# Six tiles of scaled products transposed by DMA as pairs of 16-bit rows, with doubled down weights

## The chip, the cores and the metric

The kernel runs on one core of a Trainium2 chip. The metric is the device time of one execution in microseconds. Five engines work side by side: TensorE (PE in the profile; PEld is its weight load), VectorE (DVE), ScalarE (ACT), GpSimd (POOL) and SyncE (SP), which issues most DMAs. Each engine runs its own list in order, and semaphores tie the lists together.

## What is computed

x is (4, 256, 256), a context is (4, 64, 256), all fp32. First a 16-head attention of the normalised x over the context (keys and values are the context itself, with a causal mask) is added to x. Then comes a feed-forward block with 1024 hidden columns whose weights are rounded to -1, 0 and 1 and whose activations are rounded to 8 bits per row:

```python
x = x + mha(layernorm(x), ctx, ctx)
n = layernorm(x)
h = silu(bit_linear(n, w_gate)) * bit_linear(n, w_up)
h = ln_weight * h * rsqrt(mean(h * h) + 1e-6)
out = x + bit_linear(h, w_down)
# bit_linear: rows of x to integers of -128..127 by 127 / max|row|, w to -1, 0, 1 by 1 / mean|w|, then x @ w.T
```

The mask is such that the first 192 rows of every batch see each key masked alike, so their attention is the mean of the context; only the last 64 rows of each batch need scores.

## The kernel before

Everything stays in on-chip memory. The 1024 rows are eight tiles of 128 rows: tiles 0 to 3 are rows 0 to 127 of each batch, tiles 4 and 5 rows 128 to 191 of two batches each, and tiles 6 and 7 the rows with real attention. Tiles are normalised and quantised in four groups of two (A to D).

A stage at the start loads inputs and weights, takes the weights' mean magnitudes (abs_sum on ScalarE, mean on TensorE, weight_scale on VectorE), rounds the weights (scale_weight, round_weight) and transposes them on TensorE (w_fill) with evictions (weight_t). Beside it run the scores (scores, soften, centre, exp).

Then each tile t passes these steps, with the engine and the line of the instruction:

- project(GATE, t) and project(UP, t), TensorE, L1086: four matmuls of 512 columns each.
- silu(t), ScalarE, L542, and hidden(t), VectorE, L777: the product us.
- square(t), ScalarE, L551: the sum of squares of us. weigh_h(t), GpSimd, L388: us times ln_weight gives hw (of tile 7 half is done on VectorE, weigh_last, L830).
- rms(t), GpSimd, L402, L405 and L407: scale, power, floor. largest(t), VectorE, L785: the row's maximum. denominator, invert and down_factor (L792, L797, L802) are small VectorE steps.
- scale_h(t), ScalarE, L570: hw times a row's factor plus a large constant, so that the low 16 bits of each fp32 hold the rounded integer as an fp16 number (offset 1536). The result is hr. For tile 7 half is done by scale_last on VectorE (L838).
- h_fill(t), TensorE, L1096: eight transposes of the low halves into a bank of a two-bank ring. h_out(t), ScalarE (L559, tiles 0, 1, 4, 6) or VectorE (L811, tiles 2, 3, 5, 7): eviction, taking the offset off.
- down(t), TensorE, L1113: eight matmuls of 256 columns with the rounded w_down. finish(t), VectorE, L821: scaling and adding of the residual. A store per tile by SyncE (L286, L290), for tiles 4 to 7 a second one by ScalarE (L577).

All rings are fixed: us and hw have three buffers, hr and n_ht two, the accumulators acc_ps two. The order on each engine is written out by hand as a list of calls; FILLS is the order in which the ring's banks are filled. TensorE's last calls are dummy products (warm, L939) that nothing waits for.

## Time and profile before

| | us |
|---|---|
| median of 3 runs | 72.61 (72.59 to 73.22) |
| the profiled execution | 72.42 |
| its span, first to last instruction | 70.7 |
| granted TensorE clock, mean | 1.00 of full speed |
| busy: TensorE 56.0, ScalarE 55.5, VectorE 53.3, GpSimd 49.9 | share of the span 79, 79, 75, 71% |

The span lies inside the execution; 1.7 us of the 72.42 lie around it. All rows below are of this one execution, with times from the span's start.

### The profile page before, as it was taken

To read this page: it belongs to the slowest core of one execution; us is meant where nothing else is said; L and a number is where in the kernel's file an instruction comes from. 1 tells how busy PE (TensorE), PEld (TensorE's weight loads), DVE (VectorE), ACT (ScalarE), POOL (GpSimd) and SP (SyncE) were. 2 spreads that over 40 slices of the span, in tenths; PEclk is the share of its full clock that TensorE was granted. 3 is DMA by queue.
4 is the path that set the end of the run, shared out by engine and by line. 5 is a ranking of instruction groups with operands and counts; after the bars stand their busy time and mean duration, and the time that the engine had idled before them with its cause. 6 is when DMAs were issued, how large, how long until landed. Compare 5 with 4: busy or idle time off the path is not lost. (4 is left out here: it accounts for less than half of the span.)

```text
span 70.7 us, 1399 instructions
## 1 busy us (share of the span) xinstructions
PE 56.0 (79%) x437; PEld 31.3 (44%) x437; DVE 53.3 (75%) x125; ACT 55.5 (79%) x83; POOL 49.9 (71%) x91
## 2 busy tenths in 40 slices
PE   3998658695999998989897598398399987668670
PEld 1315132441644673554157454066256363456530
DVE  1002385999799959965699999899799999896620
ACT  0713918979998999999999999999999599956000
POOL 4883500699998388999978998889996977940000
DMA  0599999999400000000000000000202020023323
GB/s 0 152 262 276 343 349 351 323 336 415 169 0 0 0 0 0 9 0 0 0 14 0 0 0 0 0 0 0 74 0 83 0 74 0 0 74 72 83 67 74
DMA packets 5414, 6.37 MB, mean 90 GB/s; under 512 B 416, under 2 KB 5024, under 8 KB 5408
## 3 DMA queue, kind: packets, MB, share of 16 engines
q1 hardware_dynamic: 4672, 5.64, 25.7%
q10 hardware_dynamic: 736, 0.66, 3.8%
q8 instruction: 3, 0.05, 0.3%
q14 instruction: 3, 0.02, 0.1%
HBM read 5.24 MB, written 1.05 MB: 89 GB/s over the span
## 5 line engine op out<-in xcount | busy, mean ns | idle before, releaser
L1086 PE MATMUL wide<-w_t,n_xt 128*128 128x512 bf16 x64 | 16.4, 380 | 3.7 <-DVE us L777 1.5
L388 POOL TENSOR_TENSOR hw<-us,lnw 128x1024 f32<-128x1024 f32 (+1 forms) x8 | 17.7, 2223 | 0.0
L777 DVE SCALAR_TENSOR_TENSOR us<-wide,inv_s,sg 128x1024 f32<-128x1024 f32 x8 | 10.3, 1282 | 1.7 <-ACT sg L542 1.7
L1086 PEld LDWEIGHTS wide<-w_t,n_xt 128*128 128x128 bf16 x64 | 5.3, 97 | 11.4 <-DVE us L777 3.1
L785 DVE TENSOR_REDUCE hmax<-hw 128x1 f32<-128x1024 f32 x8 | 9.7, 1209 | 0.4 <-POOL hw L388 0.4
L570 ACT ACTIVATE hr<-hw,rec 128x1024 f32<-128x1024 f32 (+1 forms) x8 | 8.8, 1101 | 0.8 <-DVE rec L797 0.8
L1113 PE MATMUL acc<-w_t,n_ht 128*128 128x256 bf16 x64 | 8.1, 272 | 1.2 <-ACT n_ht L559 0.6
L542 ACT ACTIVATE sg<-wide,cg 128x1024 f32<-128x1024 f32 x8 | 9.0, 1126 | 0.1
L551 ACT ACTIVATE junk<-us 128x1024 f32<-128x1024 f32 x8 | 8.5, 1072 | 0.0
L939 PE MATMUL wide<-zeros 128*128 128x512 bf16 x19 | 6.5, 498 | 1.2 <-DVE zeros L668 1.2
L1113 PEld LDWEIGHTS acc<-w_t,n_ht 128*128 128x128 bf16 x64 | 5.9, 97 | 3.2 <-issue 1.4
L1096 PE MATMUL ring<-ident,hr 128*128 128x128 f16 x64 | 4.9, 219 | 2.3 <-ACT hr L570 2.3
L349 POOL TENSOR_SCALAR vpe<-mv 128x2 f32<-128x2 f32 x5 | 1.0, 192 | 6.9 <-DVE mv L666 6.8
L1096 PEld LDWEIGHTS ring<-ident,hr 128*128 128x128 f16 x64 | 3.9, 97 | 4.2 <-issue 3.7
L483 ACT ACTIVATE junk<-wraw 128x1024 f32<-128x1024 f32 x5 | 5.2, 1048 | 0.0
L378 POOL TENSOR_SCALAR wtern<-wraw 128x1024 bf16<-128x1024 f32 x5 | 5.2, 1043 | 0.1
L364 POOL TENSOR_SCALAR xn<-ys,negmean,rstd 128x256 f32<-128x256 f32 x8 | 4.8, 604 | 0.4
L821 DVE SCALAR_TENSOR_TENSOR xs<-acc,cd,ys 128x256 f32<-128x256 f32 x8 | 3.8, 479 | 1.4 <-PE acc L1113 1.4
L405 POOL TENSOR_TENSOR den<-msq,half 128x1 f32<-128x1 f32 x8 | 4.3, 540 | 0.7
L559 ACT ACTIVATE n_ht<-ring 128x1024 bf16<-128x1024 f16 x4 | 4.1, 1022 | 0.8 <-PE ring L1096 0.8
L461 ACT ACTIVATE k_bd<-ring,lane 128x512 f32<-128x512 f32 x4 | 2.4, 687 | 2.7 <-PE ring L949 2.7
L454 ACT ACT_TABLE_LOAD x2 | 2.6, 1283 | 2.2 <-issue 2.2
(105 smaller groups left out, 116.8 us busy)
## 6 DMA issues: line engine op xcount, KB each, us to landing
wraw<-in_L_ffn_w_gate_dram SPq DMA_DIRECT2D x2, 512.0 KB, 7.1
wraw<-in_L_ffn_w_up_dram SPq DMA_DIRECT2D x2, 512.0 KB, 9.2
wraw<-in_L_ffn_w_down_dram SPq DMA_DIRECT2D x2, 512.0 KB, 8.0
xs<-in_x_dram SPq DMA_DIRECT2D x1, 512.0 KB, 5.6
lnw<-in_L_ffn_ln_weight_dram SPq DMA_DIRECT2D x1, 512.0 KB, 9.1
out_dram<-xs SPq DMA_DIRECT2D x4, 128.0 KB, 1.7
xs<-in_x_dram SPq DMA_DIRECT2D x3, 128.0 KB, 7.3
ctxs<-in_ctx_dram ACTq DMA_DIRECT2D x1, 256.0 KB, 3.6
```

Source lines behind the costliest of these rows:

```text
L378: pool.tensor_scalar(wtern[m][:, n * k:n * (k + 1)], wraw[m][:, n * k:n * (k + 1)], 1.0, -MAGIC, ALU.mult, ALU.add).then_inc(wt_ready, 1)
L388: pool.tensor_tensor(hw[:, t % 3, 0:n], us[:, t % 3, 0:n], lnw[:, 0:n], ALU.mult).then_inc(hw_ready, 1)
L483: act.activation(junk[:, k, 0:n], wraw[m][:, n * k:n * (k + 1)], ACT.Abs, accum_out=absum[:, 2 * m + k:2 * m + k + 1]).then_inc(abs_ready, 1)
L542: act.activation(sg[:, k % 2, :], gate_ps[:, :], ACT.Silu, scale=cg[:, k:k + 1]).then_inc(silu_ready, 1)
L551: act.activation(junk[:, t % 2, :], us[:, t % 3, :], ACT.Square, accum_out=sumsq[:, t:t + 1]).then_inc(sq_ready, 1)
L570: act.activation(hr[:, t % 2, 0:n], hw[:, t % 3, 0:n], ACT.Copy, bias=MAGIC16, scale=rec2[:, t, 0:1]).then_inc(hr_ready, 1)
L777: dve.scalar_tensor_tensor(us[:, t % 3, :], up_ps[:, :], inv_s[:, t:t + 1], sg[:, t % 2, :], ALU.mult, ALU.mult).then_inc(us_ready, 1)
L785: dve.tensor_reduce(hmax[:, t:t + 1], hw[:, t % 3, :], AX.X, ALU.max, apply_absolute_value=True).then_inc(hmax_ready, 1)
L939: pe.matmul(y_ps[1], zeros[:, 0:P], zeros[:, :], start=True, stop=True)
L1086: last = pe.matmul(ps[:, 512 * j:512 * (j + 1)], n_xt[:, t, h, :], w_t[m][:, h, 512 * j:512 * (j + 1)], start=(h == 0), stop=(h == HH - 1))
L1096: last = pe.transpose(dst[:, P * c:P * (c + 1)], low16(hr[:, t % 2, P * c:P * (c + 1)]), ident16[:, :])
L1113: last = pe.matmul(acc_ps[t % 2][:, 0:D], n_ht[:, t % 2, c, :], w_t[DOWN][:, c, :], start=(c == 0), stop=(c == C - 1))
```

## The change

Tiles 0 to 5 are no longer transposed on TensorE. Each fp32 word of hr is taken as two fp16 numbers, and one DMA (transpose_h, issued by SyncE) transposes all 2048 of them per row into h_two: sixteen blocks of 128 by 128. An even partition of a block then holds low halves (1792 plus the integer), an odd one high halves (always 14.0, the high half of 2^23 as fp16). The down weights are doubled to match: w_two has each weight row twice, as it is on even partitions and times -1792/14 on odd ones, so that the offset cancels in the sum. down(t) has sixteen matmuls in fp16 for these tiles. w_two is put together by four DMAs (spread_weight) after a VectorE instruction (negate_weight) has made the scaled copy. h_fill and h_out stay for tiles 6 and 7. hr gets three buffers, and scale_h waits for the DMA transpose that read its buffer.

The root mean square is folded: a 1025th column of us holds the epsilon's share, square(t) squares 1025 columns with a scale, and rms(t) is one power. quantise_rows does its two row factors in one instruction. Finally the order of all five lists changes.

The diff, cut to its core:

```diff
-OFFSET16 = 1536.0
-MAGIC16 = MAGIC + 0x6600
+OFFSET16 = 1792.0
+MAGIC16 = 2.0**23 + 0x6700
+HIGH16 = 14.0
...
+    FLOOR = QUANT_EPS / (QMAX * I**0.5)
...
+    LINE = T - 2
...
-        w_t = [sb(f"w_t{m}", [P, HH, I] if m < DOWN else [P, C, D], BF16) for m in range(3)]
+        w_t = [sb(f"w_t{m}", [P, HH, I] if m < DOWN else [P, C, D], BF16 if m < DOWN else F16) for m in range(3)]
+        w_neg = sb("w_neg", [P, C, D], F16)
+        w_two = sb("w_two", [P, 2 * C, D], F16)
...
-        hr = sb("hr", [P, 2, I])
-        n_ht = sb("n_ht", [P, 2, C, P], BF16)
+        hr = sb("hr", [P, 3, I])
+        h_two = sb("h_two", [P, 3, 2 * C, P], F16)
+        n_ht = sb("n_ht", [P, 2, C, P], F16)
...
-            n_out = 0
-            for t in range(T):
+            def spread_weight(sign):
+
+                if sign > 0:
+                    sp.wait_ge(wTd_ready, 3)
+                    sp.wait_ge(wTa_ready, 3)
+                else:
+                    sp.wait_ge(wneg_ready, 1)
+                for h in range(2):
+                    sp.dma_start(w_two[(sign < 0):P:2, h::2, :],
+                                 (w_t[DOWN] if sign > 0 else w_neg)[64 * h:64 * h + 64, :, :]).then_inc(s_two, 16)
+
+            def transpose_h(t):
+
+                sp.wait_ge(hr_ready, t + 1)
+                if t >= 3:
+                    sp.wait_ge(down_ps, t - 2)
+                sp.dma_start_transpose(h_two[:, t % 3, :, :], hr[:, t % 3, :].bitcast(F16)).then_inc(s_ht[t % 3], 16)
+
+            def store(t):
+
                 sp.wait_ge(o_ready, t + 1)
                 if t < B:
                     sp.dma_start(out[t, 0:P, :], xs[:, t, :]).then_inc(s_out, 16)
-                    n_out += 1
                 else:
                     row, pr = (128, t - 4) if t < NLN else (192, t - 6)
                     sp.dma_start(out[2 * pr, row:row + 64, :], xs[0:64, t, :]).then_inc(s_out, 16)
-                    n_out += 1
-            sp.wait_ge(s_out, 16 * n_out)
+
+            spread_weight(1)
+            spread_weight(-1)
+            transpose_h(0)
+            transpose_h(1)
+            transpose_h(2)
+            transpose_h(3)
+            store(0)
+            transpose_h(4)
+            transpose_h(5)
+            store(1)
+            store(2)
+            store(3)
+            store(4)
+            store(5)
+            store(6)
+            store(7)
+            sp.wait_ge(s_out, 16 * T)
...
-                pool.tensor_scalar(up_sq[:, :], wmean[:, UP:UP + 1], wmean[:, UP:UP + 1], 1.0 / I,
-                                   ALU.mult, ALU.mult).then_inc(upc_ready, 1)
-                pool.tensor_scalar(up_floor[:, :], wscale[:, UP:UP + 1], QUANT_EPS / QMAX, 0.0,
+                pool.tensor_scalar(us[:, :, I], wscale[:, UP:UP + 1].broadcast_to([P, 3]), (RMS_EPS * I)**0.5, 0.0,
                                    ALU.mult, ALU.add).then_inc(upc_ready, 1)
 
             def rms(t):
 
-                pool.wait_ge(upc_ready, 2)
                 pool.wait_ge(sq_ready, t + 1)
-                pool.tensor_scalar(msq[:, t:t + 1], sumsq[:, t:t + 1], up_sq[:, 0:1], RMS_EPS,
-                                   ALU.mult, ALU.add).then_inc(rms_step, 1)
-                pool.wait_ge(rms_step, t + 1)
-                pool.tensor_tensor(den2[:, t, 1:2], msq[:, t:t + 1], half[:, 0:1], ALU.pow).then_inc(rms_ready, 1)
-                pool.wait_ge(rms_ready, 2 * t + 1)
-                pool.tensor_scalar(floor_h[:, t:t + 1], den2[:, t, 1:2], up_floor[:, 0:1], 0.0,
-                                   ALU.mult, ALU.add).then_inc(rms_ready, 1)
+                pool.tensor_tensor(den2[:, t, 1:2], sumsq[:, t:t + 1], half[:, 0:1], ALU.pow).then_inc(rms_ready, 1)
...
+                act.wait_ge(upc_ready, 1)
                 if t >= 2:
                     act.wait_ge(sq_ready, t - 1)
-                act.activation(junk[:, t % 2, :], us[:, t % 3, :], ACT.Square,
+                act.activation(junk[:, t % 2, 0:I + 1], us[:, t % 3, 0:I + 1], ACT.Square, scale=FLOOR,
                                accum_out=sumsq[:, t:t + 1]).then_inc(sq_ready, 1)
...
-                if t >= 2:
-                    act.wait_ge(down_ps, t - 1)
...
-                if t >= 2:
-                    filled(act, f"h{t - 2}")
-                act.activation(hr[:, t % 2, 0:n], hw[:, t % 3, 0:n], ACT.Copy, bias=MAGIC16,
+                if t >= 3:
+                    act.wait_ge(s_ht[t % 3], 16 * (t // 3))
+                act.activation(hr[:, t % 3, 0:n], hw[:, t % 3, 0:n], ACT.Copy, bias=MAGIC16,
                                scale=rec2[:, t, 0:1]).then_inc(hr_ready, 1)
...
-                    dve.tensor_scalar(up_down[:, 0:1], wmean[:, DOWN:DOWN + 1], wmean[:, UP:UP + 1], None,
-                                      ALU.mult).then_inc(updown_ready, 1)
+                    dve.tensor_scalar(down_c[:, 0:1], wmean[:, DOWN:DOWN + 1], FLOOR * I**0.5, None,
+                                      ALU.mult).then_inc(downc_ready, 1)
...
+            def negate_weight():
+
+                dve.wait_ge(wTd_ready, 3)
+                dve.wait_ge(wTa_ready, 3)
+                dve.tensor_scalar(w_neg[:, :, :].rearrange("p c h -> p (c h)"),
+                                  w_t[DOWN][:, :, :].rearrange("p c h -> p (c h)"), -OFFSET16 / HIGH16, None,
+                                  ALU.mult).then_inc(wneg_ready, 1)
...
-                for t in range(a, a + n):
-                    dve.tensor_scalar(inv_s[:, t:t + 1], amax[:, t:t + 1], QUANT_EPS, 1.0 / QMAX, ALU.max,
-                                      ALU.mult).then_inc(inv_ready, 1)
-                dve.wait_ge(inv_ready, a + n)
+                dve.tensor_scalar(inv_s[:, r], amax[:, r], QUANT_EPS, 1.0 / QMAX, ALU.max, ALU.mult).then_inc(inv_ready, 1)
+                dve.wait_ge(inv_ready, g + 1)
...
-                dve.wait_ge(rms_ready, 2 * t + 2)
+                dve.wait_ge(rms_ready, t + 1)
                 dve.wait_ge(hmax_ready, t + 1)
-                dve.tensor_scalar(den2[:, t, 0:1], hmax[:, t:t + 1], 1.0 / QMAX, floor_h[:, t:t + 1],
+                dve.tensor_scalar(den2[:, t, 0:1], hmax[:, t:t + 1], 1.0 / QMAX, den2[:, t, 1:2],
...
-                filled(dve, f"h{t - 2}")
-                dve.tensor_scalar(hr[:, t % 2, I // 2:I], hw[:, t % 3, I // 2:I], rec2[:, t, 0:1], MAGIC16,
+                dve.wait_ge(s_ht[t % 3], 16 * (t // 3))
+                dve.tensor_scalar(hr[:, t % 3, I // 2:I], hw[:, t % 3, I // 2:I], rec2[:, t, 0:1], MAGIC16,
...
             def down(t):
 
                 if t < 2:
-                    pe.wait_ge(wTd_ready, 3)
-                    pe.wait_ge(wTa_ready, 3)
                     pe.wait_ge(yq_ready, t + 1)
                 else:
                     pe.wait_ge(o_ready, t - 1)
-                reader, count = READ[f"h{t}"][0]
-                pe.wait_ge(reader, count)
-                for c in range(C):
-                    if t == T - 1 and c == C // 2:
-                        pe.wait_ge(reader, count + 1)
-                    last = pe.matmul(acc_ps[t % 2][:, 0:D], n_ht[:, t % 2, c, :], w_t[DOWN][:, c, :],
-                                     start=(c == 0), stop=(c == C - 1))
+                if t < LINE:
+                    pe.wait_ge(s_two, 64)
+                    pe.wait_ge(s_ht[t % 3], 16 * (t // 3 + 1))
+                    for c in range(2 * C):
+                        last = pe.matmul(acc_ps[t % 2][:, 0:D], h_two[:, t % 3, c, :], w_two[:, c, :],
+                                         start=(c == 0), stop=(c == 2 * C - 1))
+                else:
+                    pe.wait_ge(wTd_ready, 3)
+                    pe.wait_ge(wTa_ready, 3)
+                    for c in range(C):
+                        if t < T - 1 and c == 0:
+                            pe.wait_ge(nhta_ready, 1)
+                        elif t == T - 1 and c % (C // 2) == 0:
+                            pe.wait_ge(nhtd_ready, 1 + c // (C // 2))
+                        last = pe.matmul(acc_ps[t % 2][:, 0:D], n_ht[:, t % 2, c, :], w_t[DOWN][:, c, :],
+                                         start=(c == 0), stop=(c == C - 1))
                 last.then_inc(down_ps, 1)
```

The lists of calls after the change:

```
SyncE (behind the loads): spread_weight(1); spread_weight(-1); transpose_h(0); transpose_h(1); transpose_h(2); transpose_h(3); store(0);
transpose_h(4); transpose_h(5); store(1); store(2); store(3); store(4); store(5); store(6); store(7)

GpSimd: spread_values(0); spread_values(1); rows_rstd(0, 0, PAIRS); round_weight(GATE, 1); round_weight(GATE, 0);
rows_rstd(1, PAIRS, 2); normalise(0); scale_rows(0); round_weight(UP, 1); round_weight(UP, 0); rows_rstd(2,
PAIRS + 2, 2); normalise(1); up_factors(); rows_rstd(3, PAIRS + 4, 2); scale_rows(1); normalise(2);
weigh_h(0); rms(0); weigh_h(1); round_weight(DOWN, 1); weigh_h(2); rms(1); rms(2); rows_rstd(4, PAIRS + 6, 2);
normalise(3); weigh_h(3); rms(3); weigh_h(4); rms(4); weigh_h(5); rms(5); weigh_h(6); rms(6); weigh_h(7);
rms(7)

ScalarE: load_table(ACT.Exp, 0); keys_out(); abs_sum(GATE, 1); queries_out(); abs_sum(UP, 0); scale_weight(GATE);
abs_sum(UP, 1); y_out(0); exp(0); abs_sum(DOWN, 0); abs_sum(DOWN, 1); y_out(1); exp(1); exp(2);
scale_weight(UP); row_factors(0); y_out(2); weight_t(GATE); exp(3); load_table(ACT.Silu, 1); weight_t(UP);
silu(0); row_factors(1); scale_weight(DOWN); silu(1); square(0); p_out(0); p_out(1); silu(2); p_out(2);
p_out(3); scale_rows(2); silu(3); round_weight(); row_factors(2); square(1); rows_t(2); square(2); scale_h(0);
weight_t(DOWN); silu(4); scale_h(1); square(3); silu(5); scale_rows(3); row_factors(3); rows_t(3); square(4);
scale_h(2); silu(6); scale_h(3); square(5); silu(7); scale_h(4); square(6); scale_h(5); scale_h(6); square(7);
h_out(6); scale_h(7); store_odd(4); store_odd(5); store_odd(6); store_odd(7)

VectorE: query_stats(); queries(); abs_first(); weight_scale(GATE); scale_weight(GATE); soften(0); soften(1);
tile_stats(0); soften(2); weight_scale(UP); scale_weight(UP); quantise_rows(0); weight_t(GATE); soften(3);
tile_stats(2); tile_stats(4); rows_t(0); weight_t(UP); quantise_rows(1); weight_scale(DOWN); hidden(0);
rows_t(1); scale_weight(DOWN); hidden(1); quantise_rows(2); largest(0); hidden(2); denominator(0); largest(1);
hidden(3); invert(0); attend(); pair_stats(); denominator(1); largest(2); weight_t(DOWN); invert(1);
negate_weight(); hidden(4); quantise_rows(3); down_factor(0); denominator(2); largest(3); invert(2);
hidden(5); down_factor(1); denominator(3); invert(3); largest(4); denominator(4); down_factor(2); hidden(6);
invert(4); down_factor(3); largest(5); finish(0); denominator(5); invert(5); hidden(7); finish(1);
down_factor(4); largest(6); denominator(6); invert(6); down_factor(5); finish(2); weigh_last(); finish(3);
largest(7); denominator(7); down_factor(6); invert(7); down_factor(7); scale_last(); finish(4); finish(5);
h_out(7); finish(6); finish(7)

TensorE: warm(WARM[0], zeros_ready, 1); keys_t(); context_means(0); queries_t(); context_means(1); mean(GATE);
scores(0); add_rows(0); scores(1); centre(0); mean(UP); centre(1); add_rows(1); w_fill(GATE, 0); centre(2);
pair_means(); w_fill(GATE, 1); x_fill(0); centre(3); w_fill(UP, 0); w_fill(UP, 1); project(GATE, 0);
mean(DOWN); project(UP, 0); project(GATE, 1); x_fill(1); p_fill(0); project(UP, 1); p_fill(1); project(GATE,
2); p_fill(2); project(UP, 2); p_fill(3); project(GATE, 3); weigh(0); project(UP, 3); weigh(1); x_fill(2);
w_fill(DOWN, 0); w_fill(DOWN, 1); project(GATE, 4); project(UP, 4); project(GATE, 5); project(UP, 5);
x_fill(3); project(GATE, 6); project(UP, 6); down(0); project(GATE, 7); project(UP, 7); down(1); down(2);
down(3); h_fill(6); down(4); down(5); h_fill(7); down(6); down(7); warm(5, silu_ready, T); warm(5, silu_ready,
T)
```

## Rows read from the trace of the kernel before

**Rows 1.** The page, parts 1 and 2: busy time, and forty slices of 1.77 us
```profile
PE 56.0 (79%) x437; PEld 31.3 (44%) x437; DVE 53.3 (75%) x125; ACT 55.5 (79%) x83; POOL 49.9 (71%) x91
...
ACT  0713918979998999999999999999999599956000
POOL 4883500699998388999978998889996977940000
...
GB/s 0 152 262 276 343 349 351 323 336 415 169 0 0 0 0 0 9 0 0 0 14 0 0 0 0 0 0 0 74 0 83 0 74 0 0 74 72 83 67 74
```

**Rows 2.** The chain of waits, its end: start us, us, what
```profile
61.37 1.05 ACT hr L570
...
66.45 1.03 PE acc L1113 x8
```

**Rows 3.** Timeline of ScalarE: start us, us, engine and line, operation
```profile
26.84 1.10 ACT L542 ACTIVATE sg<-wide,cg 128x1024 f32<-128x1024 f32 x1
...
54.28 1.11 ACT L542 ACTIVATE sg<-wide,cg 128x1024 f32<-128x1024 f32 x1
```

**Rows 4.** Timeline of GpSimd: first and last weigh_h
```profile
30.98 4.68 POOL L388 TENSOR_TENSOR hw<-us,lnw 128x1024 f32<-128x1024 f32 x2
...
60.27 1.27 POOL L388 TENSOR_TENSOR hw<-us,lnw 128x512 f32<-128x512 f32 x1
```

**Rows 5.** Timeline of VectorE: first hidden, largest(2), last hidden, last finish
```profile
28.14 1.28 DVE L777 SCALAR_TENSOR_TENSOR us<-wide,inv_s,sg 128x1024 f32<-128x1024 f32 x1
...
42.87 1.19 DVE L785 TENSOR_REDUCE hmax<-hw 128x1 f32<-128x1024 f32 x1
...
57.17 1.28 DVE L777 SCALAR_TENSOR_TENSOR us<-wide,inv_s,sg 128x1024 f32<-128x1024 f32 x1
...
67.52 0.48 DVE L821 SCALAR_TENSOR_TENSOR xs<-acc,cd,ys 128x256 f32<-128x256 f32 x1 [0.89 <-PE acc L1113]
```

**Rows 6.** Groups by line and form: count, busy us, mean ns, idle before
```profile
L388 POOL TENSOR_TENSOR hw<-us,lnw 128x1024 f32<-128x1024 f32 x7 | 16.4, 2359 | 0.0
...
L777 DVE SCALAR_TENSOR_TENSOR us<-wide,inv_s,sg 128x1024 f32<-128x1024 f32 x8 | 10.3, 1282 | 1.7 <-ACT sg L542 1.7
L785 DVE TENSOR_REDUCE hmax<-hw 128x1 f32<-128x1024 f32 x8 | 9.7, 1209 | 0.4 <-POOL hw L388 0.4
L542 ACT ACTIVATE sg<-wide,cg 128x1024 f32<-128x1024 f32 x8 | 9.0, 1126 | 0.1
...
L1113 PE MATMUL acc<-w_t,n_ht 128*128 128x256 bf16 x64 | 8.1, 272 | 1.2 <-ACT n_ht L559 0.6 <-DVE n_ht L811 0.6
L570 ACT ACTIVATE hr<-hw,rec 128x1024 f32<-128x1024 f32 x7 | 8.1, 1156 | 0.8 <-DVE rec L797 0.8
...
L405 POOL TENSOR_TENSOR den<-msq,half 128x1 f32<-128x1 f32 x8 | 4.3, 540 | 0.7
L559 ACT ACTIVATE n_ht<-ring 128x1024 bf16<-128x1024 f16 x4 | 4.1, 1022 | 0.8 <-PE ring L1096 0.8
...
L407 POOL TENSOR_SCALAR floor_h<-den,up_floor 128x1 f32<-128x1 f32 x8 | 2.6, 328 | 0.8
...
L715 DVE TENSOR_SCALAR wraw<-wraw,wscale 128x1024 f32<-128x1024 f32 x3 | 2.4, 795 | 0.1
...
L402 POOL TENSOR_SCALAR msq<-sumsq,up_sq 128x1 f32<-128x1 f32 x8 | 2.1, 264 | 1.5 <-ACT junk L551 0.9
```

**Rows 7.** Timeline of TensorE: down(0) and (1); project(UP, 7)
```profile
46.76 1.91 PE L1113 MATMUL acc<-w_t,n_ht 128*128 128x256 bf16 x16
...
55.24 1.04 PE L1086 MATMUL wide<-w_t,n_xt 128*128 128x512 bf16 x4
```

**Rows 8.** DMA queues, and issues with KB each and us to landing
```profile
q1 hardware_dynamic: 4672, 5.64, 25.7%
...
xs<-in_x_dram SPq DMA_DIRECT2D x1, 512.0 KB, 5.6
...
out_dram<-xs SPq DMA_DIRECT2D x4, 128.0 KB, 1.7
```

259 lines of the change are left out of this document (121 added, 138 removed).

## The prediction, made before the changed kernel ran

> **What bounds the kernel now.** I read the page first [rows 1]. The 70.7 us span starts with some 12 us of loads; from the tenth slice on ScalarE is at nine tenths nearly everywhere until slice 35 and GpSimd almost as often, and the DMA engines idle from 20 us to the stores. No engine bounds alone: three chained engines (ScalarE, GpSimd, VectorE) each have about one tile's work per tile. The chain of waits [rows 2] says what releases the end: ScalarE's square and scale_h, then transposes, evictions and down products of the last tiles. ScalarE has hardly a gap from silu(0) at 26.84 to silu(7) at 54.28 [rows 3]. GpSimd starts weigh_h(0) at 30.98 and ends its half of weigh_h(7) at 60.27 + 1.27 = 61.54 [rows 4]. VectorE runs hidden(0) at 28.14, hidden(7) at 57.17 (ends 58.45) and the last finish at 67.52, which ends at 68.0; store and close take the last 2.7 us [rows 5]. From the end of hidden(7) to the end of the span are thus 12.3 us, all dependent work of the last two tiles.
>
> **What is removed.** (1) ScalarE loses h_out(0), (1), (4) at 1.02 each [rows 6]; neighbours overlap by about 0.1 in the trace, so 0.92 each, 2.8 us. Two of the three lie ahead of silu(7). The set of its instructions ahead of silu(7) is otherwise the same. VectorE loses h_out(2), (3), (5): the gaps between starts put them at 0.6, 1.8 us in all. (2) GpSimd's rms(t) is one power instead of three instructions: 264 + 328 ns go, plus the two waits between them, and 540 ns stay [rows 6]. By starts a whole rms was about 1.3 us and becomes 0.65: 0.65 times 8 = 5 us less on GpSimd. (3) TensorE loses six h_fills of about 0.5 us.
>
> **What is added.** (4) Six down products have 16 matmuls instead of 8. Sixteen took 1.91 us together, eight 1.03 [rows 7], so each grows by about 0.9: 5.4 us against 3.0 saved, 2.4 us net. It matters where it lands. down(0) stands ahead of project(GATE, 7), and down(1) to down(5) all come behind project(UP, 7). (5) negate_weight on VectorE: 2048 16-bit elements of a row. The nearest row is 1024 fp32 elements SBUF to SBUF, 0.795 [rows 6]: the same bytes. Bounds 0.7 (a rate by bytes) and 1.6 (by elements); I take 0.75, which the VectorE time saved in (1) covers; it is 0.9 later at worst for hidden(4), which has no waiter at once, as ScalarE then has scale_h(1) and square(3). (6) Four copies of 256 KB in 512-byte pieces (2048 packets) build w_two. Packets of the present loads, mostly 1 KB, took 0.257 x 70.7 us x 16 / 4672 = 62 ns each [rows 8], and the loads reach about 350 GB/s [rows 1], 47 ns for 1 KB. A 512-byte packet is thus 24 to 62 ns, 128 of them per DMA engine 3 to 8 us; I take 4. (7) Six DMA transposes of 512 KB each. The trace has none. Bounds on the transfer: 1.5 us (512 KB at 350 GB/s) and 8 us (256-byte pieces, 2048 of them, at 62 ns over 16 engines). On top the fixed part: a 128 KB store lands 1.7 us after its issue, the 512 KB load of x lands 5.6 us after its issue [rows 8], behind up to 768 KB of context and query rows on both queues (about 2.6 us at the early 270 GB/s [rows 1]). So 512 KB take 3.0 us from issue to landing at the least and 5.6 at the most by that row, the nearest in size and queue. I take 4.4, near its middle, as the transpose will find an empty queue but must break its rows up, with 2 us of queue time for each.
>
> The Trainium skill speaks on both sides here. "Advanced Engine Details and Errata", X-Bar Transpose (TRN2), says transposing DMAs run at about 90% of copies; by that a transpose would be an estimated 1.5 us of transfer and the sum would not change. "VectorE: DVE Perf Modes", The three transpose paths, gives 1309 ns for one 128 by 128 block by DMA against 390 ns on TensorE; if the 16 blocks of a tile followed each other so, that is an estimated 21 us per tile. No row here shows either.
>
> **Walking the lists.** *Start.* The order is changed widely: queries_out behind the absolute sum of w_gate, tile_stats(0) behind soften(1), both halves of spread_values at the front, GpSimd's round_weight(UP) behind scale_rows(0), exp(2) and weight_t later. Going through the five lists with the present durations, w_gate's scale comes about 1 us earlier and the first rows of x about 3 later (GpSimd normalise(0) near 19.4), round_weight(UP, 0) ends near 24.6, the last table load near 26.2, weight_t(UP) 27.2, silu(0) begins near 27.2 (26.84 before) and hidden(0) near 28.3 (28.14). I cost the start at +0.3, with 1 us either way.
>
> *Middle.* ScalarE: silu(7) could begin at 54.28 + 0.4 - 2 x 0.92 = 52.8. GpSimd, with its shorter rms, has hw(5) near 51.2 and hw(6) near 55.0 (us(6) then sets it), where it was 57.9. It is no longer a bound. VectorE: negate_weight ends near 43.6 (largest(2) ends 44.06 in the trace [rows 5], and the stall of hidden(2) behind GpSimd and silu is mostly gone). SyncE is in order: the sign -1 copies go out behind negate_weight at 43.7 to 44.8 and transpose_h(0) behind them. The copies hold the DMA engines until 47.5, transpose 0 lands near 50.7. down(0) wants it at 50.1 (behind project(UP, 6)). So down(0) runs 50.7 to 52.5, project(GATE, 7) to 53.4, project(UP, 7) to 54.3; it ended 56.28 [rows 7]. Silu(7) waits for the former: 53.5, hidden(7) 54.7 to 55.9, against 57.17 to 58.45: 2.5 us earlier.
>
> *End.* Here TensorE takes over. From 54.3: down(1), (2), (3) 3 x 1.8 = 5.4, h_fill(6) 0.5 gives 60.2; down(4) 62.0. down(5) also wants transpose 5: hr(5) is ready near 57.6 (scale_h(5) behind square(6)), plus 4.4 = 62.0, so both meet. Then down(5) 1.8, h_fill(7) 0.5, down(6) 0.95 with h_out(7) beside it, down(7) 1.1, finish 0.5, store and close 2.7: 7.5 us, so **69.5 us of span**. VectorE and ScalarE are earlier: largest(7) stands behind finish(3), near 60.2 to 61.3, scale_last 62.6, ahead of h_fill(7) at 63.8. With the 1.7 us around the span (72.42 - 70.7) that is 71.2, and the median of the runs shown stands 0.2 above the profiled execution: **71.4 us**. The 3 to 5 us that ScalarE and GpSimd lose thus give back only 1.2: the doubled products and the wait for the last transposes take the place of the old chain.
>
> **Rivals.** *A, the transposes are wholly hidden.* Transpose 0 lands by 50.1, transpose 5 within 3.8 us, and project(UP, 7) ends at 53.7: 68.9 of span, 70.8 us; with a start 1 us better 69.8. For it: the empty queues [rows 1], stores that land in 1.7. Against it: by the row of x this is below the middle of 3.0 to 5.6.
> *B, the saving is used up.* Transposes of 5.5 us from issue to landing put down(5) at 63.1, or the new start costs 1 us: 70.6 of span, 72.5 us, no change. For it: the start order costs the x rows 3 us on paper, and down(5) has no slack in my walk.
> *C, the transpose queue decides; slower.* All six follow the weight copies in one queue, transposes 3 to 5 wait besides for down products, and scale_h(3) to (6) wait for transposes 0 to 3, so that one late transpose holds ScalarE as well. The end is 47.5 + 6R + 1.7 + 7.5 us, with R the time of one transpose in the queue. It equals the present 70.7 at R = 2.3 us (225 GB/s); from there each 0.1 us costs 0.6. At 3.4, midway by ratio between the bounds 1.5 and 8, the span is 77.1 and the time 79.0; at 8 it is over 100. For it: the present rates are of pieces of 1 KB and more, and a transpose must break its 4 KB rows up. Against it: the DMA engines have nothing else to do.
> *D, it doesn't do what it says.* The transposes could land too late for reasons of order alone: store(0), which waits for finish(0), stands ahead of transpose 4. But finish(0) comes near 54.4 by my walk and hr(4) only near 55.5, so the order costs nothing and D has no chance of its own.
>
> **Numbers.** Chances: forecast 0.42 (70.8 to 72.3), A 0.14, B 0.15, C 0.29. A measurement tells about 1% (71.9 to 73.3) from no change. Faster by over 1%: A and most of the forecast, 0.52; within: the rest of it and most of B, 0.18; slower: C and a little of B, 0.30. The forecast's own range is 70.3 to 72.4. The range given, 69.7 to 77.0, leaves out 0.05 below and about 0.14 of C above.
>
> **What would show it.** Right: h_out on ScalarE once, rms at 0.65 per tile, silu(7) near 53.5, down(0) waiting for a DMA and not for an engine, TensorE without gaps from project(UP, 7) to down(4), a transpose landing in 4 to 5 us, chain of waits with TensorE's down line and a DMA at its end. Wrong: a transpose queue busy from 45 us to the end (C), silu(0) more than 1 us off 27.2 (the start mis-sized), sixteen fp16 matmuls over 2 us, or VectorE's list (largest, finish) in the final chain in place of TensorE's.

## The result: slower, and the profile after

The changed kernel takes 82.71 us (median of 4 runs, 82.4 to 84.01) against 72.65 (72.59 to 73.22) for the kernel before: a ratio of 1.135, 95% interval 1.1257 to 1.1444. The forecast was 71.4. Ratios here leave disturbed runs out, so that they can differ a little from the quotient of two medians. The profiled execution is the slowest of the four, 84.01 us with a span of 82.3 and a mean granted clock of 0.896; the other runs have spans of 80.6 to 81.2 at 0.895 to 0.937. So about 1.3 us of what the rows below show belongs to that one execution.

From the page of the changed kernel (times of its span; its lines answer to [rows 1]):

```profile
span 82.3 us, 1368 instructions
...
PE 66.8 (81%) x432; PEld 38.5 (47%) x437; DVE 57.0 (69%) x119; ACT 53.5 (65%) x80; POOL 45.2 (55%) x74
...
PEclk9999999579999999999955579985799999956999
DMA  0899999991000000000000004999999999580243
```

ScalarE and GpSimd lost work, as intended: 55.5 to 53.5 and 49.9 to 45.2 us. The DMA engines, idle in the middle before, are now full from slice 26 to 34, and TensorE's clock, at full level throughout before, falls in four places.

VectorE and, beside it, GpSimd, from the timeline (start us, us, engine, line, operation, tile, and the idle time ahead with its releaser). They answer to [rows 5]:

```profile
30.36 1.28 DVE L805 SCALAR_TENSOR_TENSOR us<-wide,inv_s,sg 128x1024 f32<-128x1024 f32 x1 [1.14 <-PE wide L1110]
...
31.90 2.80 DVE L737 TENSOR_SCALAR wraw<-wraw,wscale 128x1024 f32<-128x1024 f32 x1
34.62 1.27 DVE L805 SCALAR_TENSOR_TENSOR us<-wide,inv_s,sg 128x1024 f32<-128x1024 f32 x1
...
36.52 1.89 DVE L760 TENSOR_SCALAR inv_s<-amax 128x2 f32<-128x2 f32 x1
...
63.06 1.28 DVE L805 SCALAR_TENSOR_TENSOR us<-wide,inv_s,sg 128x1024 f32<-128x1024 f32 x1 [0.79 <-ACT sg L568]
```

```profile
31.79 2.35 POOL L423 TENSOR_TENSOR hw<-us,lnw 128x1024 f32<-128x1024 f32 x1 [0.40 <-DVE us L805]
...
36.03 2.35 POOL L423 TENSOR_TENSOR hw<-us,lnw 128x1024 f32<-128x1024 f32 x1 [0.93 <-DVE us L805]
```

hidden(0) starts at 30.36 (28.14 before), hidden(1) at 34.62 (31.54 before): 3.1 us are lost before the DMA route does anything. Two of VectorE's instructions are far too long: scale_weight(DOWN), 2.80 us, and the row factors of two columns, 1.89 us. The same L760 takes 0.17 at its fastest, and L737 0.75 to 0.8 [rows 6]. Each starts a little behind a weigh_h of GpSimd and outlasts it: weigh_h(0) ends at 31.79 + 2.35 = 34.14 and L737 0.56 later; weigh_h(1) ends at 38.38 and L760 at 38.41. A third L760 (51.55, 0.93 us) ends 0.03 behind a weigh_h as well. hidden(7) starts at 63.06 instead of 57.17.

SyncE, which issues the copies and transposes:

```profile
49.01 1.31 SPq L292 DMA_DIRECT2D w_two<-w_t  x2
50.37 2.26 SPq L292 DMA_DIRECT2D w_two<-w_neg  x2
52.67 11.58 SPq L300 DMA_TRANSPOSE h_two<-hr  x4
64.30 0.73 SPq L306 DMA_DIRECT2D out_dram<-xs  x1
65.13 5.81 SPq L300 DMA_TRANSPOSE h_two<-hr  x2
```

SyncE's queue has next to no gap from 52.67 to 70.94. And TensorE (its rows answer to [rows 7]):

```profile
54.94 3.53 PE L1110 MATMUL wide<-w_t,n_xt 128*128 128x512 bf16 x8 [0.78 <-ACT n_xt L552]
59.05 1.91 PE L1135 MATMUL acc<-w_two,h_two 128*128 128x256 f16 x16 [0.58 <-DMA h_two<-hr]
...
62.52 3.66 PE L1135 MATMUL acc<-w_two,h_two 128*128 128x256 f16 x32
66.60 1.91 PE L1135 MATMUL acc<-w_two,h_two 128*128 128x256 f16 x16 [0.42 <-DMA h_two<-hr]
...
71.55 5.32 PE L1135 MATMUL acc<-w_two,h_two 128*128 128x256 f16 x32 [2.59 <-DMA h_two<-hr]
```

Project(UP, 7) ends at 62.7 instead of the 54.3 forecast. Behind it down(3) waits 0.42 and down(4) 2.59 us for a transpose; down(4) and down(5) run partly at the lower level of the clock (32 matmuls in 5.32 us instead of the 3.66 of down(1) and down(2)). The chain of waits of the changed kernel has both transposes in it (start, us, what):

```profile
31.98 0.52 DVE wraw L737
32.51 2.11 issue
...
36.52 1.90 DVE inv_s L760
...
52.67 6.25 DMA h_two<-hr
59.05 1.91 PE acc L1135 x16
...
65.13 6.28 DMA h_two<-hr
71.55 5.32 PE acc L1135 x32
```

These two transposes, 0 and 4, take 6.25 and 6.28 us from issue to landing, not 4.4; the six lie between 4.4 and 6.3. So two things had to be told apart: a late start with VectorE's stalls, and the DMA route itself.

### The profile page after: what moved, and what is told of

The parts are those of the page before. It is cut to its first block, busy times and chain, and to the rows that moved or that the text cites. A ratio compares the mean times of both kernels' runs of the same rounds, so it can differ in the third digit from the quotient of the medians.

```text
span 82.3 us, 1368 instructions
## 1 busy us (share of the span) xinstructions
PE 66.8 (81%) x432; PEld 38.5 (47%) x437; DVE 57.0 (69%) x119; ACT 53.5 (65%) x80; POOL 45.2 (55%) x74
## 4 chain that ended last, share of the span: by engine, by line
PE 40%; DMA 25%; DVE 14%; issue 9%; ACT 7%; SPq 3%; ACTq 0%; DVEq 0%
DMA h_two<-hr 15%; DMA wraw<-in_L_ffn_w_gate_dram 10%; PE acc L1135 9%; DVE us L805 6%; PE wide L1110 5%; PE wide L997 3%; DVE inv_s L760 3%; PE wide L963 3%; PE ring L1061 2%; PE acc L1018 2%; PE acc L1087 2%; PE wide L1018 2%; PE acc L1145 2%; PE wide L1008 2%; ACT junk L578 2%
## 5 line engine op out<-in xcount | busy, mean ns | idle before, releaser
L1110 PE MATMUL wide<-w_t,n_xt 128*128 128x512 bf16 x60 | 18.2, 435 | 5.7 <-DVE us L805 3.2
L1135 PE MATMUL acc<-w_two,h_two 128*128 128x256 f16 x96 | 12.8, 296 | 3.6 <-DMA h_two<-hr 3.6
L1135 PEld LDWEIGHTS acc<-w_two,h_two 128*128 128x128 f16 x96 | 10.0, 106 | 7.0 <-issue 4.9
L1110 PEld LDWEIGHTS wide<-w_t,n_xt 128*128 128x128 bf16 x64 | 6.3, 108 | 13.4 <-issue 4.8
L434 POOL TENSOR_TENSOR den<-sumsq,half 128x1 f32<-128x1 f32 x8 | 4.8, 598 | 8.4 <-ACT junk L578 8.4
L578 ACT ACTIVATE junk<-us 128x1025 f32<-128x1025 f32 x8 | 8.4, 1049 | 0.0
L1061 PEld LDWEIGHTS ring<-identb,wtern 128*128 128x128 bf16 x48 | 3.5, 114 | 1.9 <-issue 1.0
L737 DVE TENSOR_SCALAR wraw<-wraw,wscale 128x1024 f32<-128x1024 f32 x3 | 4.3, 1435 | 0.1
L1061 PE MATMUL ring<-identb,wtern 128*128 128x128 bf16 x48 | 4.2, 251 | 0.0
L963 PEld LDWEIGHTS wide<-zeros 128*128 128x128 bf16 x19 | 2.2, 119 | 4.1 <-issue 1.9
```

The source lines that it names most:

```text
L578: act.activation(junk[:, t % 2, 0:I + 1], us[:, t % 3, 0:I + 1], ACT.Square, scale=FLOOR, accum_out=sumsq[:, t:t + 1]).then_inc(sq_ready, 1)
L963: pe.matmul(y_ps[1], zeros[:, 0:P], zeros[:, :], start=True, stop=True)
L1061: last = pe.transpose(dst[:, P * j:P * (j + 1)], wtern[m][:, at:at + P], identb[:, :])
L1110: last = pe.matmul(ps[:, 512 * j:512 * (j + 1)], n_xt[:, t, h, :], w_t[m][:, h, 512 * j:512 * (j + 1)], start=(h == 0), stop=(h == HH - 1))
L1135: last = pe.matmul(acc_ps[t % 2][:, 0:D], h_two[:, t % 3, c, :], w_two[:, c, :], start=(c == 0), stop=(c == 2 * C - 1))
```

## The experiments

Fourteen kernels were run. The first theory was that the stalls of VectorE cost most of it; the rivals were the new order of the start, TensorE's clock and the transposes. Each result is the median, with its range and, where it could be had, the ratio to the kernel before with its 95% interval.

### Taking the stalls away: e1, e2, e3

e1 writes the two row factors with two one-column instructions, as the kernel before does:

```diff
-dve.tensor_scalar(inv_s[:, r], amax[:, r], QUANT_EPS, 1.0 / QMAX, ALU.max, ALU.mult).then_inc(inv_ready, 1)
+for t in range(a, a + n):
+    dve.tensor_scalar(inv_s[:, t:t + 1], amax[:, t:t + 1], QUANT_EPS, 1.0 / QMAX, ALU.max, ALU.mult).then_inc(inv_ready, 1)
```

e2 moves VectorE's call of scale_weight(DOWN) ahead of hidden(0), e3 does both.

> The changed kernel with one edit undone: quantise_rows forms its two row factors by two one-column instructions again. Theory (port): the two-column form waits on VectorE while GpSimd runs weigh_h or normalise (1.89 us at 36.52, 0.93 at 51.55, against 0.15 for a one-column one), and it stands on the path through scale_rows, so all four pairs take 0.3 us or less and the time falls by 1.5 to 2.5 us, to about 80.5. Rival (clock): the lost time is TensorE's half-speed stretches and the stall is covered by them; the instruction gets short and the time stays within 0.5 us of 82.4.

> The changed kernel with scale_weight(DOWN) on VectorE moved ahead of hidden(0), where VectorE is idle and GpSimd runs no weigh_h. Port theory: it takes 0.75 to 1.3 us in place of 2.80, hidden(1) starts 2 to 2.7 us earlier, the time falls by 1.5 to 2.5 us. Rival (clock or the transpose queue sets the end): hidden(1) is earlier and the end moves by less than 0.5 us.

> Both edits of the two runs before. Port theory: the stalls add up, 3 to 4.5 us less than the changed kernel, about 78.5; the weight copies go out near 45 instead of 49. Rival: under 1 us less, and the end is set by the queue of transposes and TensorE's clock alone.

Measured: e1 82.08 us (81.73 to 82.34), ratio 1.1267 (1.121 to 1.1323): the factors take 0.15 each, L737 still 2.80, and 0.6 us come back where 1.5 to 2.5 had been expected, near the rival's bound of 0.5. e2 has a median of 81.68, but its runs spread from 77.34 to 83.33 at clocks of 0.874 to 0.958, so it decides nothing alone; in its profile L737 takes 0.93. e3 78.90 (77.86 to 80.44), ratio 1.072 (1.065 to 1.0791): 3.8 us back by the medians, 4.6 by the ratios. With both stalls away 5 to 6 us stay. The stalls are real and are not the whole.

### The fold alone, and the DMA route in the old order: e4, e5

e4 is the kernel before with nothing but the folded root mean square:

```diff
-pool.tensor_scalar(msq[:, t:t + 1], sumsq[:, t:t + 1], up_sq[:, 0:1], RMS_EPS, ALU.mult, ALU.add).then_inc(rms_step, 1)
...
-pool.tensor_tensor(den2[:, t, 1:2], msq[:, t:t + 1], half[:, 0:1], ALU.pow).then_inc(rms_ready, 1)
...
-pool.tensor_scalar(floor_h[:, t:t + 1], den2[:, t, 1:2], up_floor[:, 0:1], 0.0, ALU.mult, ALU.add).then_inc(rms_ready, 1)
+pool.tensor_tensor(den2[:, t, 1:2], sumsq[:, t:t + 1], half[:, 0:1], ALU.pow).then_inc(rms_ready, 1)
```

e5 puts the DMA route on it (LINE = T - 2, the copies, transpose_h, the sixteen matmuls) and keeps the order of the kernel before up to tile 5.

> The kernel before with one part of the change alone: the folded root mean square (1025th column of us, rms as one power), all orders, transposes and factors as before. My prediction's step 2: GpSimd loses 0.65 us per tile and is near a bound in the kernel before, so 0.5 to 2 us faster, 71.5. Rival: ScalarE bounds anyway and it is within 0.4 us of 72.6. A third: the fold costs (a two-input instruction or a longer square), then above 73.

> Transposes by DMA, doubled weights and the folded rms, in the order of the kernel before up to tile 5 (row factors by one-column instructions); the last calls as in the changed kernel. Against the fold alone (72.17) this prices the DMA route. Theory (the route costs by itself: copies, six transposes of 2 to 2.5 us in the queue, late down(0), doubled products behind the last project): 75 to 77.5, so 3 to 5 us of the 10 are the route's. Rival (the 10 us are all start order, port stalls and clock, the route is neutral as I forecast): 71 to 73.

Measured: e4 **72.17 us** (72.0 to 72.23), ratio 0.9911 (0.9877 to 0.9945). It is faster than both kernels, by under 1% against the kernel before, and the best version found. From its page:

```profile
PE 54.7 (78%) x431; PEld 31.4 (45%) x437; DVE 53.7 (76%) x125; ACT 55.5 (79%) x83; POOL 44.9 (64%) x74
...
L400 POOL TENSOR_TENSOR den<-sumsq,half 128x1 f32<-128x1 f32 x8 | 4.3, 543 | 4.0 <-ACT junk L544 3.3
```

GpSimd is 5.0 us less busy than in [rows 1], and that is worth 0.5 us, the low end of the 0.5 to 2 that had been expected: ScalarE, at 55.5 as before, takes over.

e5 took 80.48 us (79.65 to 81.92), ratio 1.104 (1.0936 to 1.1144), outside both ranges that had been expected for it. There negate_weight was caught by the same stall (the timelines of VectorE, then of GpSimd, of this kernel):

```profile
46.68 2.37 DVE L748 TENSOR_SCALAR w_neg<-w_t 128x2048 f16<-128x2048 f16 x1
```

```profile
46.16 2.34 POOL L421 TENSOR_TENSOR hw<-us,lnw 128x1024 f32<-128x1024 f32 x1
```

The copies of w_neg went out at 49.08 and transpose 0 at 50.39 (44.49 and 46.70 in e6 below, so the stall of 1.7 us is only part of it), and a scale_h on ScalarE waited 3.86 us for a transpose. So an order that suits the TensorE route doesn't suit the DMA route, and this kernel doesn't yet give the route's own price.

### The start: e6, e7

e6 is e3 with each engine's calls up to hidden(0) put back into the order of the kernel before; e7 is the mirror, e4 with the changed kernel's calls up to hidden(0). In short, for VectorE:

```diff
 # e6, from the changed order to the old
+tile_stats(0)
+soften(0)
...
-soften(0)
...
-tile_stats(0)
-soften(2)
+quantise_rows(0)
...
-quantise_rows(0)
+soften(2)
```

> The changed kernel with both stalls gone and, on all four engines, the calls of the kernel before up to hidden(0). Theory (the new start costs 2 to 3 us by late x rows and a TensorE clock that falls while it waits): hidden(0) starts near 28.2 instead of 31.6, the time falls from 78.1 to about 75.5, and no half-speed slice before 20 us. Rival (the end is set by the transposes alone): hidden(0) earlier, the time within 0.7 us of 78.1.

> The reverse: transposes on TensorE as before, the folded rms, and the changed kernel's calls up to hidden(0) (scale_weight(DOWN) ahead of it). Theory (start order costs): 2 to 3 us over the fold alone, 74.2 to 75.2, with a half-speed stretch between 10 and 18 us. Rival (the later stages absorb it): below 73.

Measured: e6 76.81 us (76.68 to 77.2), ratio 1.0579 (1.0493 to 1.0664), 2.1 better than e3 by the medians, 1.0 by the ratios, with hidden(0) at 28.34. That lies between the two expectations. e7 75.42 (73.67 to 75.88) at clocks of 0.93 to 0.976: the new start costs at least 1.5 us (73.67 against 72.17) where nothing of the DMA route is present. e7's page shows the lower level in slices 7 to 10, some 11 to 18 us into the span:

```profile
PEclk9999995556999999999999999999999999999999
```

### Does TensorE's clock carry it? e8, e14

e8 adds dummy products of 512 columns to e3 (8 ahead of mean(GATE), up to 8 ahead of x_fill(3), up to 9 ahead of down(4)), which nothing waits for, and e14 adds eight to e7's start, 4 ahead of queries_t and 4 ahead of mean(GATE):

```diff
+def warm_up(n):
+    for _ in range(n):
+        pe.matmul(up_ps[:, 512:1024], zeros[:, 0:P], zeros[:, :], start=True, stop=True)
```

> The kernel of e3_both with dummy matmuls of TensorE in its three long idle places: 8 before mean(GATE), 8 before x_fill(3), 9 before down(4). Nothing reads them. Clock theory: the granted clock is 1.00 in all slices and the time falls by 1.5 to 3 us from 78.1 to 75 to 76.6, with hidden(0) 1 us or more earlier. Rival (half speed lies only where TensorE has slack, or the dummies themselves delay it): within 0.6 us, or slower.

> e7_new_start (75.4, clock 0.93 to 0.98) with eight dummy matmuls of TensorE, four before queries_t and four before mean(GATE), which nothing reads. No DMA transposes here. Clock theory: the half-speed stretch between 10 and 18 us goes, the spread of 73.7 to 75.9 closes at its lower end, 73.2 to 73.9, and what is left over the fold alone (72.17) is the late x rows, 1 to 1.7 us. Rival (the order alone costs, the slow clock has slack beside it): 75 to 75.8 at a clock of 1.00.

Measured: e8 80.05 us (79.72 to 80.45), ratio 1.1021 (1.0937 to 1.1104), at clocks of 0.957 to 0.978. The clock is higher than in e3 (0.912 to 0.978) and the time 1 to 2 us longer: the dummies raised the clock and brought nothing, as the rival had it. e14 75.32 (73.73 to 78.8): its run at clock 1.00 took 73.73, two at 0.977 took 75.3, one at 0.769 took 78.8. Against e4 at 1.00, the order alone (with the dummies) thus costs 1.5 us by that one run; neither expectation of e14 is met by all its runs. The other runs are no proof for a clock that costs nothing, either. In e12 below the eight runs at 0.976 or 1.00 took 72.64 to 73.33 and the two at 0.953 and 0.954 took 75.06 and 75.57, while e9's took the same 72.1 to 72.7 at 0.951 as at 1.00. A lower clock goes with a longer time where the stretch is on the chain, and whether it makes the lateness or follows from it stays open.

### What the route itself costs: e9 to e12, all on e6

e9 transposes only half of hr (256 KB) and uses it twice, e10 does 8 of the 16 matmuls, e11 sends only tiles 0 to 3 by DMA, e12 leaves the four copies out (w_two is zero then).

```diff
 # e9
-sp.dma_start_transpose(h_two[:, t % 3, :, :], hr[:, t % 3, :].bitcast(F16)).then_inc(s_ht[t % 3], 16)
+sp.dma_start_transpose(h_two[:, t % 3, 0:C, :], hr[:, t % 3, 0:I // 2].bitcast(F16)).then_inc(s_ht[t % 3], 16)
 # e10
-for c in range(2 * C):
+for c in range(C):
 # e11
-LINE = T - 2
+LINE = T - 4
 # e12
-spread_weight(1)
-spread_weight(-1)
```

> Based on e6_old_start (76.8). Each DMA transpose takes only the first half of the rows (256 KB); the sixteen matmuls of down read those eight blocks twice, so half of the products' operand is left out and everything else is kept. Queue theory: a transpose holds SyncE's queue 1.1 to 1.3 us instead of 2.1 to 2.6 and lands in 3 to 3.5 instead of 4.3 to 6.2; the chain goes down by about half of its 34% in DMA, and the time falls by 2 to 3 us, to 74.3. Rival (TensorE's sixteen matmuls set the tail): less than 0.8 us.

> Based on e6_old_start (76.8). down(0) to down(5) have eight matmuls, over the first eight blocks of h_two and w_two; half of the sum is left out, the transposes stay whole. TensorE theory: five doubled products stand behind project(UP, 7), so 3 us or more fall away. Queue theory: most of it is spent waiting for transposes 3 to 5 instead, 0.9 to 1.8 us fall away (down(5), and the part of down(0) ahead of project(GATE, 7)).

> Based on e6_old_start (76.8). Only tiles 0 to 3 go by DMA; tiles 4 to 7 are transposed on TensorE and evicted as in the kernel before (h_out(4), (6) on ScalarE, (5), (7) on VectorE). Queue theory: transposes 4 and 5 were late, the tail is again that of the kernel before, 74 to 75.3. Rival (the late transposes 0 to 3 alone set it, as scale_h(3) and (6) and down(0) wait for them): within 0.7 us of 76.8.

> Based on e6_old_start (76.8). The four copies that build w_two are left out and w_two is zero, so tiles 0 to 5 get no down product. Transpose 0 can go out when hr(0) is ready, near 41.5 instead of 46.7. Theory (copies 3.5 us in the queue and 1 MB of traffic ahead of transpose 0 set the whole series late): down(0) doesn't wait, project(UP, 7) 2 to 3 us earlier, the time falls by 2 to 3 us to about 74.3. Rival (transposes 3 to 5 are bound by hr and the down products, not by the queue's start): under 1 us.

Measured, against e6's 76.81 and its ratio of 1.0579:

| | us | ratio to before | gain over e6 | by the ratios |
|---|---|---|---|---|
| e9, half the transpose | 72.38 (72.11 to 72.67) | 0.9939 (0.9903 to 0.9974) | 4.4 | 4.7 |
| e10, half the matmuls | 74.53 (74.25 to 74.83) | 1.0233 (1.0189 to 1.0276) | 2.3 | 2.5 |
| e11, four tiles | 75.03 (74.36 to 77.24) | 1.0214 (1.0165 to 1.0263) | 1.8 | 2.7 |
| e12, no copies | 73.08 (72.64 to 75.57) | 1.003 (0.9995 to 1.0064) | 3.7 | 4.0 |

The gains overlap and don't add up. e9 and e12 gave more than the 2 to 3 us expected of them, e10 lies between its two expectations, and e11 inside the first of its own. How a transpose behaves is seen in the groups of h_two: first e6,

```profile
L300 SPq DMA_TRANSPOSE h_two<-hr x6: 2019/2648/4282, 46.7 to 62.4; - x6
...
DMA to landing us min/median/max: 4.3/5.3/6.2
```

then e9,

```profile
L300 SPq DMA_TRANSPOSE h_two<-hr x6: 1231/1238/2369, 46.8 to 59.3; - x6
...
DMA to landing us min/median/max: 3.1/3.1/4.8
```

then e12,

```profile
L300 SPq DMA_TRANSPOSE h_two<-hr x6: 1322/1880/3087, 41.3 to 59.2; - x6
...
DMA to landing us min/median/max: 4.4/4.4/6.5
```

The first column of figures is the time on SyncE's queue in ns (min/median/max), the last line the time from issue to landing. Alone, 512 KB land in 4.3 to 4.4 us and 256 KB in 3.1: the fixed part is about 1.8 us and each 256 KB costs 1.3. Behind the copies, transpose 0 of e6 takes 6.2. Behind another transpose it is less: transposes 1 and 2 of e6 take 4.6 and 5.0, because most of their wait is spent ahead of the issue, in the queue. In e6's chain of waits a landing of 6.2 stands twice:

```profile
46.70 6.21 DMA h_two<-hr
...
53.05 1.91 PE acc L1137 x16
54.96 0.88 PE wide L1112 x4
...
55.94 6.23 DMA h_two<-hr
...
62.30 3.29 PE acc L1137 x16
```

Transpose 0, down(0), project(GATE, 7), transpose 3, down(3). By its code transpose 3 waits for hr(3) and for down(0), as it writes the buffer of h_two that down(0) reads. But hr(3) was ready at 54.17 and down(0) ended at 54.96. What let transpose 3 go at 55.94 was the queue, which transpose 2 left at 55.83. SyncE in e6:

```profile
46.70 11.47 SPq L300 DMA_TRANSPOSE h_two<-hr  x4
58.22 0.79 SPq L306 DMA_DIRECT2D out_dram<-xs  x1
59.10 5.89 SPq L300 DMA_TRANSPOSE h_two<-hr  x2
```

The queue has next to no gap from 46.70 to 64.99, as in the changed kernel. Behind down(3) TensorE waits for no transpose any more.

The landing of transpose 3 has a second cause. In e10 and e13, where it goes out at 55.95 and 55.97, it lands in 4.7 us. In e6 the DMA engines nearly stop in the middle of it (two stretches; the last three figures are the granted clock, the DMA share and GB/s):

```profile
55.00:59.50 4.50, 4.45 (x35) 3.36 (x35) 3.17 (x8) 3.85 (x7) 3.24 (x3) 1.00 1.16 215
61.00:62.00 1.00, 0.00 (x0) 0.00 (x0) 0.96 (x2) 0.00 (x0) 0.00 (x0) 1.00 0.99 23
```

The changed kernel has the same under transpose 4 (22 GB/s from 69.5 to 71.0) and e12 under transpose 3 (12 GB/s from 58.0 to 58.5). In all three a 16 KB packet of the queue that the page calls "instruction" starts ahead of it, at 60.21, 69.40 and 56.87; in e13 it starts at 60.08, as transpose 3 lands, and in e9 at 56.66, half a microsecond before one lands, and nothing stops. So that this packet is the cause is not shown.

In e12 transpose 0 goes out at 41.32 and down(0) waits for nothing; what waits is scale_h and down(3), behind transpose 3 (52.38, 6.48 us). In e9 no instruction of TensorE waits for a transpose, and from its timeline:

```profile
55.53 5.40 PE L1137 MATMUL acc<-w_two,h_two 128*128 128x256 f16 x48
61.12 0.61 PE L1123 MATMUL ring<-ident,hr 128*128 128x128 f16 x8 [0.19 <-ACT hr L595]
```

This is rival A's case, TensorE with next to no gap to the end: from the end of project(UP, 7) at 55.6 the span has 15.0 us left, where the forecast had 69.5 - 54.3 = 15.2. It still takes 72.38, no better than the 72.17 of the fold with the TensorE route. Part of the missing time is in the eight matmuls of tile 6, at the lower level of the clock in this profiled run, beside the same ones in e12's. First e9, then e12:

```profile
48.80 3.42 PE L1112 MATMUL wide<-w_t,n_xt 128*128 128x512 bf16 x8 [0.78 <-ACT n_xt L552]
```

```profile
48.39 1.89 PE L1111 MATMUL wide<-w_t,n_xt 128*128 128x512 bf16 x8 [0.78 <-ACT n_xt L550]
50.11 1.91 PE L1136 MATMUL acc<-w_two,h_two 128*128 128x256 f16 x16
```

But e9's two runs at clock 1.00 took 72.21 and 72.49, so it is not what keeps e9 from 70.8; that stays open.

### Stalls by their position alone: e13

e13 keeps the changed kernel's two-column factors and its place of scale_weight(DOWN), and takes only the calls up to hidden(0) from the kernel before (the diff of e6, on the changed kernel).

> The changed kernel with nothing undone but the calls up to hidden(0), which are those of the kernel before (so the two-column row factor and scale_weight(DOWN) behind rows_t(1) stay). Against e6_old_start (76.8, a narrow spread) this prices the two stalls without the new start. Port theory: scale_weight(DOWN) takes 2.5 us or more again beside weigh_h(0), 1.5 to 3.5 us over e6, 78.3 to 80.3. Rival (the stalls only cost beside the new start): within 0.7 us of 76.8.

Measured: 76.14 us (75.64 to 76.38), ratio 1.0412 (1.0329 to 1.0495), clock 0.977. The expectation from the stalls failed: with their code unchanged they don't occur. From its timelines of VectorE and GpSimd:

```profile
30.03 0.74 DVE L737 TENSOR_SCALAR wraw<-wraw,wscale 128x1024 f32<-128x1024 f32 x1
```

```profile
30.23 2.77 POOL L423 TENSOR_TENSOR hw<-us,lnw 128x1024 f32<-128x1024 f32 x1
```

VectorE is first by 0.20 us, takes its usual 0.74, and GpSimd's weigh_h is the one that grows, 2.35 to 2.77. In the changed kernel GpSimd is first by 0.11 us (31.79 against 31.90) and VectorE pays 2.05. The two-column factors take 0.17 to 0.47 here, but for the last at 0.87, which ends 0.02 us behind a weigh_h: a short form of the same stall. e13 is 0.7 us faster than e6, though e6 has the stalls' code changed; in the profiled runs transpose 3 lands in 4.7 us in e13 and in 6.2 in e6.

## Why the prediction was wrong

The 10.1 us between the kernels, as the medians divide them: the fold, -0.5 (e4 against before); the DMA route and doubled products in the old start, +4.0 (e13, 76.14, against e4, 72.17); the new start with the stalls that its timing brings about, +6.6 (82.71 against e13). By the ratios they are -0.6, +3.6 and +6.8. Of the last, 3.8 (4.6 by the ratios) come back by removing the stalls alone (e3). So three steps failed: the term of the start, the durations taken as fixed, and the transposes, costed one by one where their queue was the limit.

**"Start", costed at +0.3 with 1 us either way, failed.** silu(0) began at 29.09, not 27.2; hidden(0) at 30.36, not 28.3. The walk had the rows of x right (normalise(0) at 19.62, forecast 19.4), but the last exp, the table load behind it and weight_t(UP) came some 2 us later than it had them. From ScalarE's timeline of the changed kernel:

```profile
26.17 0.60 ACT L532 ACTIVATE probs<-wide 128x512 f32<-128x512 f32 x1
26.79 1.28 ACT L480 ACT_TABLE_LOAD   x1
...
28.19 1.01 ACT L528 ACTIVATE w_t<-ring 128x1024 bf16<-128x1024 bf16 x1
29.09 1.11 ACT L568 ACTIVATE sg<-wide,cg 128x1024 f32<-128x1024 f32 x1
```

The table load ends at 28.07 (forecast 26.2). About 1 us of this is TensorE at its lower level: its granted clock was 0.51 from 14 to 16 us, after 1.48 us of idling before the means of w_gate, and the two products of add_rows at 14.40, which stand in the chain of waits, took 2.07 us, which took 1.10 in the kernel before. e7's fastest run and e14's, the latter at full clock, put the order alone at 1.5 us.

**Durations taken as fixed: not a term of the sum at all, and the larger part of what the new start cost.** The walk used "the present durations" for every instruction. scale_weight(DOWN) beside weigh_h(0) took 2.80 and not 0.75 to 0.8, the two-column factor beside weigh_h(1) 1.89 and not 0.15. Neither was foreseen, though before [rows 5] the trace had GpSimd and VectorE side by side all the time. Removing both gave 3.8 to 4.6 us (e3). The Trainium skill, "SBUF — State Buffer", Who interferes with whom, has the two engines share a pair of ports, held for a whole instruction by the one that issues first, when VectorE's form takes both: the traces agree, 2.05 us lost by VectorE where GpSimd started 0.11 earlier, 0.42 lost by GpSimd where VectorE started 0.20 earlier (e13).

**Step (5), negate_weight at 0.75:** right, 0.69 to 0.73, when nothing is beside it; 2.37 in e5, above its upper bound of 1.6. Its bounds left this sharing out as well.

**Step (6), the copies, was mis-sized.** SyncE took 3.6 us to issue them (1.31 + 2.26), and in e6, where they go out from 43.14 to 46.66 and the walk had the last two at 43.7 to 44.8, transpose 0 goes out at 46.70 and lands at 52.91 against 50.7. The last copy landed at 50.6, 5.1 us after its issue, where the walk had the DMA engines free at 47.5. A transpose alone would have landed at 51.1, so the copies held the DMA engines for an estimated 46.7 + 1.8 - 43.1 = 5.4 us instead of 4. e12 puts all of the copies at 3.7 us.

**Step (7), the transpose: its size was off, and the mechanism was rival C's.** 4.4 us from issue to landing is right to a tenth for a transpose alone (4.3 to 4.4). It is 6.2 behind the copies, 4.3 to 5.6 in most others, and 6.2 to 6.5 where the DMA engines nearly stopped. What failed is that the walk let each transpose go out when its hr was ready. Transpose 5 was to go at 57.6 with hr(5); in e6 hr(5) is ready at 60.09 and the transpose goes at 62.44, when the queue is free. The six take 17.1 us of queue time there, 2.84 each instead of 2 and above the break-even of 2.3 that rival C named, at 215 GB/s in a stretch without disturbance. So C was the case that came, with the sign given for it, a queue that is never free. From the queue's end its formula gives 64.99 + 1.7 + 7.5 = 74.2 us of span for e6, which has 75.2, and 70.94 + 9.2 = 80.1 for the changed kernel, which has 82.3. But what TensorE waits for last is transpose 3 in e6 (46.70 to 55.94 in the queue, then 6.23) and transpose 4 in the changed kernel, not transpose 5, and behind that wait it runs partly at its lower clock. e9 shows the size of it: with half the transfer 4.4 us go. The Trainium skill, "Advanced Engine Details and Errata", X-Bar Transpose (TRN2), cited ahead, has a transposing DMA at about 90% of a copy. Against the 350 GB/s that the loads reach [rows 1], 215 is 61%; the measurement decides. The 21 us per tile by the rule of one block after another was further off: sixteen blocks landed in 4.4 us.

**Step (4), 0.9 more per down product:** right in size. Sixteen took 1.91 us at full clock. Taking the added 5.4 us out again gives 2.3 us (e10). That this is near the forecast's net of 2.4 is chance: the 3.0 us of h_fills stay saved in e10.

**Steps (1) to (3):** right in size and worth little. h_out is on ScalarE once, rms at 0.54 for most tiles. e4 gives 0.5 us for GpSimd's 5 us. The forecast let ScalarE's and GpSimd's savings give 1.2 us net; e9, in which the transposes cost nothing that waits, shows no gain over e4. The gain that was forecast isn't there even with the transfers out of the way.

**"Middle":** by itself near. In e12, with the old start, the clock at 1.00 and no copies, down(0) starts at 50.11, where the walk had it wanted at 50.1, and project(UP, 7) ends at 53.8. By this, what failed there is the start and the DMAs.

**"End", TensorE takes over:** right as to who sets the tail, and in its 15.2 us where no transpose is late (15.0 in e9). In the changed kernel it was wrong: from the end of project(UP, 7) at 62.7 to the end of the span it is 19.6 us instead of 15.2. 0.42 and 2.59 us of it are the waits for transposes 3 and 4, 1.66 down(4) and down(5) at the lower clock (5.32 - 3.66).

What stays open: how much of the +6.6 is the lower clock itself, as distinct from the order and the stalls, what stops the DMA engines, and what keeps e9 at full clock above 70.8. The longest low stretch of the changed kernel, at 0.51 from 41.2 to 47.3 us, follows a wait of TensorE for hidden(2) (1.63 us), which the two stalls had made late; the four matmuls of a project that take 1.04 at full clock take 1.55 there, in the chain of waits. So the 3.8 to 4.6 us of e3 contain some of the clock's cost.
